# Routed expert blocks of 384 rows in place of 512 in an audio tower's mixture of experts

**Profile.** How to read it: one execution, slowest core, us unless ns; L and a number is a source line. 1 busy time by engine, 2 the same in 40 slices (tenths; PEclk the granted TensorE clock), 3 DMA queues, 4 the chain that set the end, 5 groups by cost and what they waited for, 6 DMA issues and landing times. The chain is left out here.

```text
span 3258.1 us, 53064 instructions
## 1 busy us (share of the span) xinstructions
PE 2898.4 (89%) x14620; PEld 2323.4 (71%) x14620; DVE 1979.9 (61%) x7307; ACT 1609.2 (49%) x3130; POOL 904.1 (28%) x786
## 2 busy tenths in 40 slices
PE   7999688989999989999988999998989956999995
PEld 5888577777777777777777777777777744666563
DVE  3321677777777777777777777777777741222221
ACT  2210455555555555555555555555555523555553
POOL 0000111111211111122111112211111223888887
PEclk9999899999999999999999999999999977999998
DMA  5321400000000000000000000000000017888885
GB/s 170 123 102 67 140 19 21 15 15 15 20 17 16 24 15 15 15 18 20 15 21 19 15 15 16 20 17 17 22 15 15 15 33 200 187 191 184 177 188 98
DMA packets 140249, 189.70 MB, mean 58 GB/s; under 512 B 42896, under 2 KB 106896, under 8 KB 140048
## 3 DMA queue, kind: packets, MB, share of 16 engines
q1 hardware_dynamic: 73568, 152.45, 15.2%
q0 software_dynamic: 64896, 35.24, 8.0%
q10 hardware_dynamic: 1584, 0.15, 0.0%
HBM read 127.14 MB, written 62.51 MB: 58 GB/s over the span
## 5 line engine op out<-in xcount | busy, mean ns | idle before, releaser
L854 ACT ACTIVATE a<-bank,ntau 111x221 f32<-111x221 f32 (+1 forms) x1024 | 399.3, 442 | 626.8 <-DVE ntau L1018 619.0
L801 PE MATMUL bank<-at_full,v_full 111*128 111x222 f32 (+1 forms) x2048 | 518.1, 376 | 71.5 <-ACT at_full L875 71.0
L1002 DVE MAX8 cand<-bank 111x8 f32<-111x221 f32 (+1 forms) x1024 | 352.7, 386 | 368.2 <-PE bank L755 349.3
L755 PE MATMUL bank<-k_full,q_only 128*111 128x222 f32 (+1 forms) x2048 | 500.9, 369 | 2.7 <-ACT a L854 2.7
L801 PEld LDWEIGHTS bank<-at_full,v_full 111*128 111x128 f32 (+1 forms) x2048 | 368.8, 196 | 178.9 <-ACT at_full L875 161.9
L1495 POOL DMA_INDIRECT out_T<-yrow,ids x280 | 432.0, 1543 | 150.9 <-issue 83.9
L755 PEld LDWEIGHTS bank<-k_full,q_only 128*111 128x111 f32 (+1 forms) x2048 | 375.9, 184 | 41.6 <-issue 11.8
L1005 DVE MATCH_REPLACE8 z_rest<-cand,bank 111x221 f32<-111x221 f32 (+1 forms) x1024 | 379.8, 379 | 0.0
L1100 POOL DMA_INDIRECT bins<-xrow,slot_i x256 | 352.8, 1378 | 87.8 <-issue 74.8
L1009 DVE MAX8 cand<-z_rest 111x8 f32<-111x221 f32 (+1 forms) x1024 | 348.7, 382 | 37.5
L875 ACT ACTIVATE at_full<-bank 111x442 f32<-111x442 f32 x512 | 274.9, 537 | 195.5 <-PE bank L787 194.2
(11 more groups left out here) (199 smaller groups left out, 5082.3 us busy)
## 6 DMA issues: line engine op xcount, KB each, us to landing
wb<-wblk SPq DMA_DIRECT2D x70, 768.0 KB
raw<-in_xT SPq DMA_DIRECT2D x32, 792.0 KB, 5.9
xr<-bins SPq DMA_DIRECT2D x70, 288.0 KB, 2.9
h_scratch<-stage SPq DMA_DIRECT2D x8, 888.0 KB, 4.9
h_next<-h_scratch SPq DMA_DIRECT2D x32, 222.0 KB, 6.0
h_res<-h_scratch SPq DMA_DIRECT2D x32, 222.0 KB, 2.5
out_T<-brow SPq DMA_DIRECT2D x32, 222.0 KB
bins<-zrows SPq DMA_DIRECT2D x18, 288.0 KB, 2.1
```

The costliest lines, as they stand in the source:

```text
L755: last = nc.tensor.matmul(z[u % 2][0:NI[c], c * TP:(c + 1) * TP], q_only[j][p][:, q0:q0 + NI[c]], k_full[p][:, b * TP:(b + 1) * TP], start ...
L801: last = nc.tensor.matmul(y[:, b * TP:(b + 1) * TP], v_full[0:n, b, jc, cols], at_full[u % 2][0:n, jc, :], start=u == 0 and jc == 0, stop= ...
L854: last = nc.scalar.activation(a[u % 2][0:NI[c], c, 0:T], z[u % 2][0:NI[c], c * TP:c * TP + T], ACT.Relu, bias=ntau[0:NI[c], u, c:c + 1])
L1002: nc.vector.max(cd[0:NI[c], c, 0:8], zu[0:NI[c], c * TP:c * TP + T])
```

**Old kernel.**

| what | before |
|---|---|
| median time | 3258.58 us (3257.87 to 3258.88) |
| profiled execution: own time | 3259.8 us |
| profiled execution: span | 3258.1 us |
| PE, DVE, ACT, POOL busy, share of the span | 89%, 61%, 49%, 28% |
| first and last request of `wx` that the trace holds | 2718.6 and 3209.4 us |
| zero stores into `bins`, 288 KB each | 18 |
| scatters of 128 rows | 280 |
| weight loads | 70 of 768 KB |

**Computes.**

```python
probs = jax.nn.softmax(logits, axis=-1)
top_v, top_i = jax.lax.top_k(probs, K)                     # K = 2 of E = 8
cw = jnp.zeros_like(probs).at[jnp.arange(T)[:, None], top_i].add(top_v)
hr = jax.nn.gelu(jnp.einsum('td,efd->etf', t, rw1) + rb1[:, None, :], approximate=False)
oe = jnp.einsum('etf,edf->etd', hr, rw2) + rb2[:, None, :]   # D = 128, F = 512
routed = jnp.einsum('etd,te->td', oe, cw)
return (shared + routed).reshape(b, s, d)
```

**Modification.** BLK goes from 512 to 384. With it HALFB goes from 35 to 44, the blocks from 70 to 88, the scatters of a block (SUB) from 4 to 3, and the ring's spare rows (TRASH) from 1536 to 1152. The accumulators in PSUM keep their banks of 512 columns, and the instructions take the first 384. A table of block starts gets AHEAD = 37 entries for each region in place of 28. The weights loaded for a block are unchanged.

```diff
-BLK = 512
+BLK = 384
...
+AHEAD = (G * NT - 1) // BLK + 1
...
-            past = sb3("past", [1, NBIN, FB * 7])
+            past = sb3("past", [1, NBIN, AHEAD])
...
-                        sp.wait_ge(added[r], 64 * len(range(r, NBLK, RING)))
+                        sp.wait_ge(added[r], 16 * SUB * len(range(r, NBLK, RING)))
...
-                        three(up_banks[fb % 2][:], weights(b, "up_hi", fb), weights(b, "up_lo", fb),
+                        three(up_banks[fb % 2][:, 0:BLK], weights(b, "up_hi", fb), weights(b, "up_lo", fb),
                               xb_hi[r][:], xb_lo[r][:]).then_inc(up_made, 1)
...
-                        nc.tensor.matmul(dn_banks[b.ring()][:], weights(b, "dn", fb).bitcast(F32), gact[fb][:],
+                        nc.tensor.matmul(dn_banks[b.ring()][:, 0:BLK], weights(b, "dn", fb).bitcast(F32), gact[fb][:],
                                          start=fb == 0, stop=fb == FB - 1).then_inc(dn_made, 1)
...
-                        nc.scalar.activation(gact[fb][:], up_banks[fb % 2][:], ACT.Gelu,
+                        nc.scalar.activation(gact[fb][:], up_banks[fb % 2][:, 0:BLK], ACT.Gelu,
                                              bias=wx[b.ring()][:, fb:fb + 1]).then_inc(gelu_made, 1)
...
-                        wait(dve, added[r], b.turn(64) - 64)
+                        wait(dve, added[r], b.turn(16 * SUB) - 16 * SUB)
                         nc.vector.tensor_copy(ids[r][:], spare[r][:])
-                        nc.vector.tensor_tensor(yrow[r][:], yt_bank[:].rearrange("p (s d) -> p s d", s=SUB),
+                        nc.vector.tensor_tensor(yrow[r][:], yt_bank[:, 0:BLK].rearrange("p (s d) -> p s d", s=SUB),
```

More of the change, by code:

```diff
@@ L179, in build @@
         id_base, id_run = sbuf("id_base", [IC, 4]), sbuf("id_run", [IC, 4])
-        ahead = sbuf("ahead", [1, FB * 7])
+        ahead = sbuf("ahead", [1, AHEAD])
         number = sbuf("number", [1, 64])
@@ L288, in _ @@
                                    allow_small_or_imprecise_dtypes=True)
-                    nc.gpsimd.iota(ahead[:], [[BLK, FB * 7]], base=0, channel_multiplier=0,
+                    nc.gpsimd.iota(ahead[:], [[BLK, AHEAD]], base=0, channel_multiplier=0,
                                    allow_small_or_imprecise_dtypes=True)
@@ L1372, in x_high @@
                         act.wait_ge(xt_made, b.at(1, 1))
-                        nc.scalar.activation(xb_hi[b.ring()][:], xt_bank[:], ACT.Copy).then_inc(xb_hi_made, 1)
+                        nc.scalar.activation(xb_hi[b.ring()][:], xt_bank[:, 0:BLK], ACT.Copy).then_inc(xb_hi_made, 1)
                     def gelu(b, fb):
@@ L1383, in y_out @@
                         wait(act, yt_made, b.at(1, -2))
-                        nc.scalar.activation(yd[b.ring()][:], dn_banks[b.ring()][:], ACT.Identity,
+                        nc.scalar.activation(yd[b.ring()][:], dn_banks[b.ring()][:, 0:BLK], ACT.Identity,
                                              bias=wx[b.ring()][:, FB:FB + 1]).then_inc(yd_made, 1)
@@ L1407, in tables @@
                         dve.drain()
-                        nc.vector.tensor_tensor(past[:], counts[:].unsqueeze(2).broadcast_to([1, NBIN, FB * 7]),
-                                                ahead[:].unsqueeze(1).broadcast_to([1, NBIN, FB * 7]), ALU.is_gt)
+                        nc.vector.tensor_tensor(past[:], counts[:].unsqueeze(2).broadcast_to([1, NBIN, AHEAD]),
+                                                ahead[:].unsqueeze(1).broadcast_to([1, NBIN, AHEAD]), ALU.is_gt)
                         dve.drain()
@@ L1445, in x_low @@
                         dve.wait_ge(xb_hi_made, b.at(1, 1))
-                        nc.vector.tensor_tensor(xb_lo[b.ring()][:], xt_bank[:], xb_hi[b.ring()][:].bitcast(F32),
+                        nc.vector.tensor_tensor(xb_lo[b.ring()][:], xt_bank[:, 0:BLK], xb_hi[b.ring()][:].bitcast(F32),
                                                 ALU.subtract).then_inc(xb_lo_made, 1)
@@ L1490, in step @@
                                 for r in range(RING):
-                                    pool.wait_ge(added[r], 64 * len(range(r, HALFB, RING)))
+                                    pool.wait_ge(added[r], 16 * SUB * len(range(r, HALFB, RING)))
                             pool.nop(nofuse=True)
@@ L1501, in _ @@
                     for r in range(RING):
-                        pool.wait_ge(added[r], 64 * len(range(r, NBLK, RING)))
+                        pool.wait_ge(added[r], 16 * SUB * len(range(r, NBLK, RING)))
 def kernel(x, L0_tok_W0, L0_tok_b0, L0_tok_pos0, L0_tok_W1, L0_tok_b1, L0_tok_pos1, L0_tok_W2, L0_tok_b2,
```

**After the run.** Run time went down by 0.68%.

| | before | 384 rows |
|---|---|---|
| median time, us | 3258.88 | 3232.6 |
| runs | 7, 3254.6 to 3259.86 | 7, 3228.1 to 3242.86 |
| ratio to before | | 0.9932, 95% interval 0.9917 to 0.9946 |
| profiled execution: own time, span | 3259.8, 3258.1 | 3241.22, 3239.5 |

By the medians the change makes the kernel faster by 26 us (0.8%); the ratio over all runs, 0.9932, stands for 22 us (0.7%). The median of before is here over seven runs, the 3258.58 us above over the first three of them. The changed kernel's runs spread over 15 us (four between 3228 and 3233, three between 3241 and 3243) where those of before spread over 5. The profiled one is among the slower three: it shows 18.6 us of gain, not 26.

What follows compares the result with a forecast made beforehand. GpSimd's scatters were taken to bound the kernel before, with crowded transfers and weight flight setting 5.83 us a block after. Start 2711.6 plus 88 x 5.83 = 513 plus 21.5 gave 3246 us, 8 in 10 between 3222 and 3285.

Steps and rivals of the forecast that it cites:

- GpSimd's scatters: Routed stage: 280 scatters at 1.85 us, 518 us, set the end; 264 after, 489 us, 5.55 us a block.
- the stated range: Whole kernel: 3222 to 3285 us, given 8 in 10, around 3246 us.
- GpSimd and TensorE alone: Whole kernel, if only these two engines set the pace: about 3226 us.
- the loop: Routed stage's blocks after the change: 88 at an estimated 5.83 us, 513 us.
- zero stores: Opening of the routed stage: 6.1 MB at 229 GB/s, 27 us on the path, lose a quarter, 7 us.
- The stage's start: First weight load of the routed stage: at 2718.6 us before, 2711.6 us after.
- fill and tail: Routed stage outside the 518 us of scatters: 21.5 us, added unchanged to the new sum.
- An up product of 384 columns: TensorE: stream 0.16 us, paced by its weight load at about 0.20 us; 5.6 us a block.
- The transfers: Routed stage: 18 more loads of 776 KB; all sixteen DMA engines need 5.4 us in a block of 5.6 us.
- the slower case: Routed stage: transfers can't be packed beyond about 0.87, a block takes 6.2 us, kernel 3279 us; slower given 0.32.
- the lead of one block: Routed stage: weights asked for only about one block ahead, so their flight joins the loop; estimated 5.83 us a block.

**Why the prediction was right, and where its steps were off.**

The main cause of the measured 26 us: the blocks are padded less, so GpSimd, which bound the routed stage, starts 264 scatters of 128 rows in place of 280, at 1.846 us each, 29.5 us less. A kernel with blocks of 512 rows but only 66 of them (rows beyond them left out), and so the same 264 scatters, took 3231.55 us, where the changed kernel takes 3232.6 and the kernel before 3258.83. Part of the gain is taken back by weights that arrive late: with 64 of the 768 KB of weights loaded for each block after the third, the kernel of 384 rows took 3224.5 us, 8 us less, while the kernel of 512 rows with the same cut stayed at 3258.73 (before: 3259.87).

The mechanism was forecast: GpSimd's scatters bind before, fewer of them are the gain, the transfers of the added weight loads take part of it back. The sizes were not. The forecast was some 12.5 us of gain, and more than half of it, 7 us, rested on a term that gave nothing; that the measured 26 us lie inside the stated range owes more to the width of the range than to the sum.

Point by point:

- That GpSimd's scatters set the end before, at 7.4 us a block against TensorE's 7.07, was right. With a quarter of the scatters left out the kernel took 3234.34 us, and TensorE, without a pause, became the limit.
- That scatters fall from 280 to 264 was right and was the gain.
- The forecast that GpSimd and TensorE alone would give about 3226 us came out: 3224.5 us with few weights. It held in part by luck: it took 493 us for the loop where that kernel's scatters took 488.4 us, some 5 us too much, and 7 us off for zero stores, which were not to be had.
- The zero stores that open the stage were to give 7 us, priced by bytes at 229 GB/s. From the first store to the first load of rows the time fell by 1.2 us (23.96 to 22.78). Requesting them is what takes the time, 17.16 us for sixteen before and after, while the DMA engines were busy for 0.56 of the window that holds most of them before and 0.38 after. The 229 GB/s came from the window behind it, 2700 to 2720 us, in which only the last stores and the first loads ran. The building of the block tables and the phase ahead of it took 1.95 us longer, so the stage's first up product began at 2715.86 us against 2715.60. This term failed.
- The stage's start was put at 2718.6 us, the first weight request in a stretch of the trace that began at 2715. The true first request stands at 2709.56 us. What lies outside the scatters (fill and tail) was therefore 30.6 us before (548.5 from the first request to the end, less 518), not 21.5. The misreading cancels itself in the sum, since start and fill are added. But fill and tail were also held constant, and they fell to 27.1 us: from the first up product to the first scatter it is 17.3 us before and 13.9 after, as the first block is smaller.
- An up product of 384 columns was to be paced by its 0.19 us weight load at about 0.20 us. It runs at 0.17 us, in proportion to its columns (0.23 us at 512). Rows of the changed kernel's timeline, TensorE's products and then its weight loads:

```profile
2899.08 0.34 PE L670 MATMUL bank<-xb_lo,wb 128*128 128x384 f32 x1
2899.26 0.34 PE L671 MATMUL bank<-xb_hi,wb 128*128 128x384 f32 x1
2899.43 0.48 PE L1342 MATMUL bank<-gact,wb 128*128 128x384 f32 x1
```

```profile
2898.91 0.19 PEld L670 LDWEIGHTS bank<-xb_lo,wb 128*128 128x128 f32 x1
2899.09 0.19 PEld L671 LDWEIGHTS bank<-xb_hi,wb 128*128 128x128 f32 x1
2899.26 0.36 PEld L1342 LDWEIGHTS bank<-gact,wb 128*128 128x128 f32 x2
```

  The products start 0.17 to 0.18 us apart though each load is shown with 0.19: the loads overlap each other by 0.01 to 0.02 us, and the end of one lies over the start of the product that uses it by as much. TensorE needs 5.3 us a block, not 5.6, and so keeps its time per row of 13.8 ns (5.3 / 384, as 7.07 / 512). The Trainium skill, in "TensorE: Matmul & The Clock Gate", section "Architectural detail: the array is 16× 32×32, not 1× 128×128", says that "MATMUL can begin before LDWEIGHTS completes"; the rows above are in line with it, by no more than the 0.02 us of that overlap.
- The transfers: 5.4 us of the sixteen DMA engines' work a block was forecast, and a block of 5.83 us for want of room. In the 515 us from 2710 to 3225 us of the changed kernel, the queue of plain loads and stores took 58.5% of the engines over 88 weight loads, 3.42 us each, and the queue of the scatters 29.2% over 260 scatters, three to a block, 1.74: 5.2 in all. A block took 5.73 us in the profiled execution (502.07 / 263 x 3), and GpSimd without gaps would take 5.54. The mechanism was right and its size too large: it costs 0.19 us a block in an execution on the slower side (the mid-stage stop of 3.0 us, which the kernel before has as well, included), and by estimate about half of that at the median (8.1 us over the kernel with few weights, by 88, is 0.09). The gaps in GpSimd's work, 16.6 us, lie between blocks and not inside them, so the late arrival costs, not slower scatters. The DMA share did pass 0.87, the level at which the slower case would have held: it was 0.91 from 2900 to 3000 us.
- That the lead of one block is part of the trouble was not borne out. With the weights requested 0.7 us earlier the kernel took 3242.63 us, and their flights on the chain that ended last grew from 5.2 to 5.9 us on average. The Trainium skill, in "DMA: Bandwidth & Descriptors", section "Issuing engines are not separate DMA queues", says that transfers started by the sync engine and by GpSimd run on the same sixteen DMA engines and interleave. The trace agrees: weights, rows and scatters together keep these engines busy for 0.87 to 0.95 of the time in these two kernels, and the weights' flight grew.

Added up against the kernel before, the forecast took off 7 us for the zero stores and 5 us for the loop (518 to 513), and nothing for fill and tail. The profiled execution shows the first request 0.8 us later, the loop 15.9 us shorter (517.96 to 502.07) and fill and tail 3.5 us shorter: 18.6 us. The loop was priced 11 us too dear even there, which the 7 us for the zero stores partly covered. The median is another 9 us faster than that execution; no trace of a run at the median shows where, but the late weights are the part that can shrink.

**What to carry to other kernels.**

Where work is cut into blocks of one expert each, count the padded rows first: here the gain was the 16 scatters that the smaller padding saved, and the same count at the old size gave the same time within 1 us. Look which engine has no gaps between its instructions, even if its busy share over the whole kernel is the lowest (GpSimd's 28% here), and count its steps. Loads that are made once a block don't shrink with it: with 776 KB of weights in every 5.7 us, beside rows and scatters, the DMA engines were busy for 0.91 of the time, and 8 us or more of 30 were taken back. A phase of many stores is priced by its requests, not its bytes, once each request takes longer than its transfer (1.07 us against some 0.7 us of all engines here, by estimate: 0.56 x 20 us over the sixteen stores).

**What the runs showed of the hardware.**

- An indirect DMA of 128 rows with addition takes GpSimd 1.846 us from start to start, to within 0.01 us, at a DMA share of 0.85 and of 0.60 alike, and inside a block also at 0.91. Crowded DMA engines didn't slow its issue.
- A store of zeros that begins with the reading of an address from a table took 1.07 us of the requesting queue (17.16 / 16). Where the address is fixed it took 0.46 us into `bins` (0.93 / 2) and 0.7 to 0.8 us into the output (2.04 / 3 and 2.27 / 3).
- Sixteen engines moved 209 to 216 GB/s at a share of 0.90 to 0.95 with rows of 6 KB, 1.7 KB and 0.5 KB mixed, and an earlier request only lengthened the flight.
- The runs spread over 15 us at 384 rows (seven runs) and over 5 us with few weights (four runs). That the late weights cause the spread is likely but not shown.
